# Writing out the loops of a routed-expert kernel, and copying a block's gates out of its row buffer

### What does this kernel compute?

```python
# x: (8, 512, 256); 2 heads of 128, chunks of 128 tokens; 32 experts, TOP_K = 4, inner width 96
sa, ca, ga, sb, cb, gb = (mod[:, 0], mod[:, 1], mod[:, 2], mod[:, 3], mod[:, 4], mod[:, 5])
h = _layernorm(x, axis=-1) * (1 + ca) + sa
x = x + ga * attn(h)          # gated linear attention with a decay and a state over the 4 chunks
h = _layernorm(x, axis=-1) * (1 + cb) + sb
x = x + gb * ffn(h)

# in ffn, with x the 4096 tokens:
logits = x @ router_w.T
probs = jax.nn.softmax(logits.astype(jnp.float32), axis=-1)
rw, sel = jax.lax.top_k(probs, TOP_K)
rw = rw / jnp.sum(rw, axis=-1, keepdims=True)
def body(acc, expert):
    gw, uw, dw, e = expert
    w_tok = jnp.sum(jnp.where(sel == e, rw, 0.0), axis=-1)
    h = jax.nn.silu(x @ gw.T) * (x @ uw.T)
    y = h @ dw.T
    return (acc + w_tok[:, None] * y, None)
```

### What was edited?

Every step of the first stage and every turn of the second is written out on every engine, with constants where loop registers stood. At the start of a block's step ScalarE copies the block's 128 gates from the row buffer to one of 16 columns of a new tile, and the evacuation three steps later takes its scale from there. SyncE now waits for this copy and for VectorE's computation of the destinations (both read the row buffer; both come after the transposes of the block) instead of the evacuation.

```diff
--- before.py
+++ after.py
@@ -173,6 +173,7 @@
         ye = view(shared, ye_at, TURN, D)
         xeT = view(shared, xeT_at, 2, KT, P)
 
+        gates = sa("gates", [P, TURN])
         bqk_sb = sa("bqk_sb", [P, 4])
         bab_sb = sa("bab_sb", [P, 4])
         cT_sb = sa("cT_sb", [P, KT, NB])
@@ -310,6 +311,7 @@
         expert_ready = sem("expert_ready")
         ez_ready = sem("ez_ready")
         gate_rows_ready = sem("gate_rows_ready")
+        gates_kept = sem("gates_kept")
         gb_loaded = sem("gb_loaded")
         gu_done = sem("gu_done")
         h2T_done = sem("h2T_done")
@@ -385,16 +387,8 @@
 
         def steps(eng, body):
 
-
-
-            for s in (0, 1):
-                body(s, s // 2, s % 2, True, s >= 1, False, True)
-            with eng.Fori(1, NB // 2 - 1) as j:
-                for par in range(2):
-                    body(2 * j + par, j, par, True, True, True, True)
-            for s in (NB - 2, NB - 1):
-                body(s, s // 2, s % 2, True, True, True, s < NB - 1)
-            body(NB, NB // 2, 0, False, True, True, False)
+            for s in range(NB + 1):
+                body(s, s // 2, s % 2, s < NB, s >= 1, s >= 2, s < NB - 1)
 
         def wait(eng, sem_, value):
 
@@ -470,7 +464,8 @@
                 for q in range(TURN):
                     if q % SLOTS == 0:
                         found = entries(sp, 0, TURN * j + q, SLOTS, TRASH)
-                    wait(sp, ye_ready, TURN * j + q - SLOTS + 1)
+                    wait(sp, gates_kept, TURN * j + q - SLOTS + 1)
+                    wait(sp, dest_ready, TURN * j + q - SLOTS + 1)
                     sp.dma_start(xe[:, q % SLOTS, :], routed[bass.ds(found[q % SLOTS], P), :])\
                         .then_inc(xe_loaded[q % SLOTS], 16)
             turn(0)
@@ -478,7 +473,7 @@
             sp.wait_ge(table_ready, 4)
             for par in range(2):
                 sp.wait_ge(scattered[par], 16 + 16 * NC * TOP_K * NB // 2)
-            with sp.Fori(2, NTURN) as j:
+            for j in range(2, NTURN):
                 turn(j)
             results_stored(sp, NB - 2)
             for n in range(NLATE, NLATE + NC):
@@ -500,7 +495,7 @@
                         .then_inc(y_stored[q] if at == q else y_once_stored, 16)
             turn(0)
             turn(1)
-            with pool.Fori(2, NTURN) as j:
+            for j in range(2, NTURN):
                 turn(j)
 
         def move_blocks(dve, first_turn, block_table, copy_table):
@@ -581,8 +576,16 @@
                 add_x(n)
 
         def gate_blocks(act, first_turn):
+            def keep_gate(i, q):
+
+                act.wait_ge(xeT_done, i + 1)
+                wait(act, ye_ready, i - TURN + 1)
+                act.activation(gates[:, q % TURN:q % TURN + 1], xe[:, q % SLOTS, D:D + 1], ACT.Copy).then_inc(gates_kept, 1)
+
             def step(i, q, hhT_from=None):
                 p1, p2 = (q - 1) % 2, q % 2
+                if has(i, 0):
+                    keep_gate(i, q)
                 if has(i, 1):
                     act.wait_ge(gu_done, i)
                     wait(act, hh_ready, i - 2)
@@ -593,10 +596,11 @@
                     act.activation(hhT[:, p2, :], bank[hhT_from or 4 + p2][0:I, 0:P], ACT.Copy).then_inc(hhT_evac, 1)
                 if has(i, 3):
 
-                    k3, y3 = (q - 3) % SLOTS, (q - 3) % TURN
+                    y3 = (q - 3) % TURN
+                    act.wait_ge(gates_kept, i - 2)
                     act.wait_ge(ye_done, i - 2)
                     act.wait_ge(dest_ready, i - 2)
-                    act.activation((ye_once if once(i - 3) else ye)[:, y3, :], bank[6 + p1][:, 0:D], ACT.Copy, scale=xe[:, k3, D:D + 1])\
+                    act.activation((ye_once if once(i - 3) else ye)[:, y3, :], bank[6 + p1][:, 0:D], ACT.Copy, scale=gates[:, y3:y3 + 1])\
                         .then_inc(ye_ready, 1)
 
             first_turn(step)
@@ -666,7 +670,7 @@
                 if q == 9:
                     spread_table()
             pe.wait_ge(table_ready, 4)
-            with pe.Fori(2, NTURN) as j:
+            for j in range(2, NTURN):
                 known = []
                 for q in range(TURN):
                     step(TURN * j + q, j, q, known)
@@ -965,6 +969,7 @@
                     s, par = NB + 1, 1
                     normalise_after(s)
                     act.preload_act_table(ACT.Silu)
+                    step(0, 0, 5)
                     step(1, 1, 5)
                     step(2, 2, 5)
                     copy_turned(s, 0)
```

### What did one profiled run look like?

One profiled execution on the slowest core, in us unless ns is written; L12 is line 12 of the kernel. 1 busy time (PEld: TensorE's weight loads), 2 busy tenths in 40 slices (PEclk: granted clock), 3 DMA queues, 4 the chain that ended last, 5 costly groups with the idle time before them and its releaser, 6 DMA issues.

```text
span 539.6 us, 12306 instructions
## 1 busy us (share of the span) xinstructions
PE 452.3 (84%) x2716; PEld 361.8 (67%) x2717; DVE 391.6 (73%) x1460; ACT 297.8 (55%) x951; POOL 329.7 (61%) x330
## 2 busy tenths in 40 slices
PE   3969998987888989654879999599999999999930
PEld 2547666756566757443768988498887778888820
DVE  3546789878898988888588655255557778888797
ACT  1264667755858584624656555266655555555630
POOL 2003203787487887567677777777777766666660
PEclk9999999998999999968789999799999999999975
DMA  8299040717152522396347668466679998996866
GB/s 259 78 276 240 10 142 2 274 61 235 63 207 102 177 89 93 113 241 189 101 150 201 182 195 271 143 187 199 193 249 284 324 311 280 294 275 184 257 205 224
DMA packets 60960, 102.03 MB, mean 189 GB/s; under 512 B 10987, under 2 KB 44792, under 8 KB 60464
## 3 DMA queue, kind: packets, MB, share of 16 engines
q1 hardware_dynamic: 37920, 49.86, 32.9%
q0 software_dynamic: 13888, 33.85, 17.1%
q10 hardware_dynamic: 9104, 17.83, 10.9%
HBM read 59.21 MB, written 46.47 MB: 196 GB/s over the span
## 4 chain that ended last, share of the span: by engine, by line
PE 51%; DVE 18%; DMA 11%; issue 7%; ACT 6%; POOL 5%; POOLq 0%; DVEq 0%; SPq 0%; ACTq 0%
PE bank L645 16%; PE bank L658 10%; DMA shared<-routed_rows 8%; PE bank L636 5%; PE bank L1060 4%; POOL routed_rows L824 3%; ACT shared L917 3%; PE bank L654 3%; PE bank L1093 2%; PE bank L1040 2%; DVE stats L1503 2%; DVE shared L1272 2%; PE bank L1020 2%; DMA x_all<-in_x 1%; PE bank L1048 1%
## 5 line engine op out<-in xcount | busy, mean ns | idle before, releaser
L495 POOL DMA_INDIRECT weighted_rows<-shared x144 | 144.9, 1006 | 57.3 <-issue 37.1
L824 POOL DMA_INDIRECT routed_rows<-rows_mem,slot_u x128 | 131.6, 1028 | 42.3 <-issue 41.4
L645 PE MATMUL bank<-gu_sb,shared 128*128 x640 | 136.2, 336 | 3.3 <-DVE shared L513 2.4
L645 PEld LDWEIGHTS bank<-gu_sb,shared 128*128 128x128 f32 x640 | 102.6, 194 | 7.4 <-issue 6.1
L658 PE MATMUL bank<-shared 96*128 x320 | 98.8, 391 | 0.0
L589 ACT ACTIVATE shared<-bank 128x96 f32<-128x96 f32 x160 | 40.1, 250 | 80.9 <-PE bank L645 74.0
L513 DVE COPY shared<-bank 128x256 f32<-128x256 f32 x160 | 67.4, 421 | 22.8 <-PE bank L636 21.8
L599 ACT ACTIVATE shared<-bank,shared 128x256 f32<-128x256 f32 x144 | 68.1, 473 | 21.9 <-PE bank L658 7.3
L525 DVE TENSOR_TENSOR shared<-bank,shared 128x96 f32<-128x96 f32 x160 | 41.1, 257 | 53.7 <-ACT shared L589 49.9
L636 PE MATMUL bank<-ident,shared 128*128 128x128 f32 x320 | 63.7, 281 | 2.7 <-DMA shared<-routed_rows 2.6
L1060 PE MATMUL bank<-shared 128*128 128x512 f32 x128 | 60.3, 596 | 0.0
(11 more groups left out here) (209 smaller groups left out, 791.4 us busy)
## 6 DMA issues: line engine op xcount, KB each, us to landing
shared<-routed_rows SPq DMA_DIRECT2D x160, 129.0 KB
rows_mem<-weighted_rows ACTq DMA_DIRECT2D x24, 512.0 KB, 5.6
routed_rows<-rows_mem SPq DMA_DIRECT2D x1, 4128.0 KB, 24.7
x_all<-in_x SPq DMA_DIRECT2D x8, 512.0 KB, 6.5
out<-rows_mem ACTq DMA_DIRECT2D x32, 128.0 KB
rows_mem<-weighted_rows SPq DMA_DIRECT2D x8, 512.0 KB, 3.9
gu_sb<-in_gu SPq DMA_DIRECT2D x4, 960.0 KB, 9.9
shared<-in_dw SPq DMA_DIRECT2D x2, 1536.0 KB, 12.8
```

What stands on the lines that cost most here:

```text
L495: pool.indirect_dma_start(out=weighted, out_offset=bass.IndirectOffsetOnAxis(ap=dest[:, at:at + 1].bitcast(U32), axis=0), in_=(ye if at == ...
L645: ins = pe.matmul(bank[2 + p1][:, 0:2 * I], xeT[:, p1, kt, :], gu_sb[:, bass.ds(known[q - 1 + FETCH], 1), kt * 2 * I:(kt + 1) * 2 * I] .re ...
L824: pool.indirect_dma_start(out=routed, out_offset=bass.IndirectOffsetOnAxis(ap=slot_u[:, par, u:u + 1], axis=0), in_=rows[:, par, c, k, :], ...
```

### What were the times without the change?

| | |
|---|---|
| median of 3 runs | 547.56 us (545.62 to 553.16) |
| profiled execution, own time | 542.23 us |
| its span in the trace | 539.6 us |
| TensorE matmul busy | 452.3 us (84%) |
| VectorE busy | 391.6 us (73%) |
| GpSimd busy | 329.7 us (61%) |
| ScalarE busy | 297.8 us (55%) |
| mean granted TensorE clock | 0.95 of full speed |
| 160 loads of a block's rows | 129.0 KB each |

### What was predicted before the run?

GpSimd's decay masks were taken to pace the batches, TensorE with late-loaded rows the blocks. 547.6 - 5.8 (back edge) - 6 (earlier loads) - 1 (unrolled turns) = 534.8 us, nudged to 535.5 us for full DMA; range 527 to 545.

### Faster or slower?

The edit saved 2.6% of the run time.

| | before | after |
|---|---|---|
| median | 547.7 us (545.62 to 553.16, 4 runs) | 531.19 us (530.49 to 534.09, 4 runs) |
| ratio | | 0.974, 95% interval 0.9705 to 0.9775: faster |
| profiled execution, own time / span | 542.23 / 539.6 us | 531.35 / 529.5 us |

More runs of the kernel before, made beside the experiments, gave a median of 546.8 us (19 runs). The profiled execution of before is thus one of its quicker ones: the two spans differ by 10.1 us, the medians by 16.5 us. The ratio compares fast executions alone and is not the quotient of the two medians, which would be 0.970; 0.974 of 546.8 us is 14.2 us less. So the gain is between 10 and 17 us according to how it is taken, and its parts are known no better.

What follows compares the result with a forecast made beforehand.

Steps and rivals of the forecast that it cites:

- faster by over 2%: Whole kernel: the outcome case given chance 0.53, against 0.41 for within 2% and 0.06 for slower.
- term for the batch loop: Attention batches: removing the loop's only back edge, step 32.0 us against 26.2 us, takes 5.8 us off.
- term for the earlier release: Expert blocks: rows loaded sooner win back 6 of 9.5 us of waits before the transposes.
- stall near 340 us: GpSimd's block scatters: a destination waits 7.4 us for an old result store; moves earlier with the batches, itself untouched.
- How much sooner: Expert blocks: a row load starts about two steps sooner, near 2.8 us, above the longest such wait of 1.1 us.
- reserve for a full DMA: Expert blocks: only 6 of 9.5 us taken, and a slightly higher total, because DMA is nearly full (97% busy).
- Written-out turns of blocks: Expert blocks: unrolled turns may save 1 us more.
- strongest way to slower: Code fetched by busy queues stalls TensorE and GpSimd 1 to 2 us a turn, copies delay SiLU: about 560 us; slower 0.06.

### Why was the prediction right, and which of its terms were too small or too large?

The prediction was 535.5 us, with a range of 527 to 545 us and faster by over 2% as the likeliest case. Measured were 531.19 us, ratio 0.974 (0.9705 to 0.9775). The direction and the stages where the time would be won were right. The term for the batch loop was too large and the term for the earlier release too small, so the sum came within 4.3 us of the median partly by luck.

Two stretches of each kernel's trace show where the time went: from GpSimd's mask of the first batch to the end of the stall near 340 us, and from there to TensorE's last matmul.

| kernel | median | to the end of the stall | from there to the last matmul |
|---|---|---|---|
| before | 546.8 us | 303.6 us | 172.8 us |
| only the batch loop written out | 542.6 us | 301.0 us | 173.4 us |
| all loops written out, gates not copied | 539.69 us | 300.6 us | 172.9 us |
| all written out, gates copied, loads held back to the evacuation | 542.9 us | 300.5 us | 173.0 us |
| gates copied and places freed early, all loops kept | 536.93 us | 304.3 us | 167.5 us |
| changed kernel | 531.19 us | 300.8 us | 165.7 us |

The first stretch is shorter wherever the batch loop is written out, the second wherever the places are freed early. The granted clock of the second stretch was 0.99 in all six, so it is no rival there. The traces of before and of the kernel with the loads held back are of executions some 5 us quicker than their medians; what the usual executions of these two lose beyond the table no trace shows.

- **Main cause: the rows of a block are loaded sooner.** The copy of the gates frees a place of the row buffer after the transposes and not after the evacuation three steps later. With one added wait that holds the loads back to the old moment the changed kernel took 542.9 us instead of 531.19 us, so the earlier release is worth 11.7 us in it by the medians, and 7.3 us by the two traces. Added alone to the kernel before, with all loops kept, it brought 546.8 us to 536.93 us, 9.9 us, and 5.3 us in the traces. TensorE's weight loads and matmuls waited 6.9 and 2.6 us for rows before the change, 13.8 and 6.8 us with the loads held back, and not at all after.

- **How much sooner: 2.8 us forecast, 5.3 us measured.** The prediction had a load start about two steps sooner. Pair the issues of the 160 row loads with the transposes of the 160 blocks, in order: between 360 and 400 us a load went out 4.8 us before its transposes in the kernel before (median) and 10.2 us in the kernel after (10.2 us too with the loops kept), so nearly four steps of 1.42 us sooner. Where the transposes had to wait, between 400 and 480 us, they started up to 6.8 us after the issue with the loads held back, which is more than the 4.8 us of lead and less than 10.2.

- **The term of 6 us for the earlier release was reached wrongly and was too small.** The prediction added TensorE's waits for rows, 6.9 us of weight loads and 2.6 us of matmuls, to 9.5 us and took 6 of them, since DMA was nearly full. The sum counts pauses twice. In the kernel before a weight load and its matmul start together, at the end of the same pause:

```profile
420.38 0.20 PEld L636 LDWEIGHTS bank<-ident,shared 128*128 128x128 f32 x2 [1.07 <-DMA shared<-routed_rows]
420.38 0.44 PE L636 MATMUL bank<-ident,shared 128*128 128x128 f32 x2 [0.67 <-DMA shared<-routed_rows]
```

- Nor do such waits price the stage: with all loops written out and no copy they were 12.1 and 6.1 us, and the stretch behind the stall took 172.9 us, as before (172.8). What the release gave was 5.3 to 7.3 us in the traces and 9.9 to 11.7 us by the medians.

- **The reserve for a full DMA was not borne out.** In the slice from 420 to 440 us the DMA engines went from 0.97 busy and 314 GB/s to 1.00 and 336 GB/s, while the matmuls of the gate/up line went from 49 to 56, and no transpose waited for its rows. The lead of a load over its use was the tight thing there, for holding the loads back with the same traffic to move gave 48 matmuls. Some cost may be left: the changed kernel did 54 to 56 of these matmuls in each slice from 400 to 480 us, with DMA at 0.96 to 1.00, and 59 in each from 360 to 400 us, with DMA at 0.67 and 0.76. No run isolates that.

- **The back edge of the batch loop: 5.8 us forecast, 4.2 us there, about 3 us at the end of the stall.** The prediction took the step from batch 2 to 3 (26.2 us) as the normal one and gave all that the step across the back edge had more (32.0 us) to the loop. Written out, that step still takes 28.05 us, and the one from batch 5 to 6 takes 28.63 us, longer than the 26.46 us before: steps differ without any loop. On VectorE 2.68 us stood at the back edge in which it waited for nothing that the profile shows, and 3.58 us in front of a weight load of TensorE; both are gone. Of the 4.4 us of lead at batch 7 only 2.8 us arrived at GpSimd's first block scatter, and 2.7 us did with the batch loop alone written out (542.6 us, ratio 0.9935). The Trainium skill ("Runtime: NRT & Kernel Launch", section "Instruction fetch mechanics") says that a taken branch out of the small window of fetched code must wait for a fetch of the target. By that rule a long loop body pays once a turn; the gap of 2.68 us at the turn, and its absence in written-out code, agree.

- **Why 1.6 us of the batches' lead was lost** between batch 7 and the scatters is not settled. The last GpSimd pause in front of a batch of scatters is 3.14 us in the trace after and 1.75 us before, since VectorE had the slots ready only 2.8 us sooner (254.23 and 257.03 us). It is 3.14 us too with the batch loop alone written out, but 1.74 and 1.78 us in the two other kernels without a batch loop, where batch 7 itself had less lead. What decides between the two no run isolated.

- **The stall near 340 us was forecast to stay, and it stayed.** It ends when GpSimd has come to the scatter of block 32. From the first block scatter to this one 41.3 us pass in all six kernels (41.28 before and after, 41.29 to 41.33 in the four others), 32 times 1.29 us, and TensorE goes on 2.9 us behind it in all six. TensorE reached the stall sooner and waited 7.94 us instead of 5.70 us. So whatever makes the first 48 blocks quicker is given back there; only what moves GpSimd's own start, or what lies behind the stall, reaches the end.

- **Written-out turns of blocks: 1 us forecast, 2.9 us by the medians** (542.6 us with the batches alone written out, 539.69 us with the blocks too). The ratios' intervals overlap, 0.9904 to 0.9965 and 0.985 to 0.9946, so the size is open. Behind the stall the traces have 0.6 us between these two, and 1.8 us between the two kernels with the early release (167.5 and 165.7 us), which fits the forecast better. TensorE's short pauses before the gate/up weights fell from eight to three, 2.6 to 1.0 us, which bears out some of it.

- **The strongest way to slower did not come.** Written-out code was to starve for instructions beside a full DMA. The two instruction queues moved 0.77 MB after and 0.49 MB before, 0.5% and 0.3% of the DMA engines' time, and TensorE's issue pauses became fewer. The copies in front of each SiLU took 196 ns each on a ScalarE busy for 59% of the span. With the loads held back, the kernel with copies took 542.9 us and the one without 539.69 us, so by the medians they could cost up to 3.2 us; behind the stall the two traces took 173.0 and 172.9 us, so there they cost nothing that can be seen.

Writing out the batch loop, then the block loops, then adding the copy and the release takes the medians down by 4.2, 2.9 and 8.5 us. These are steps of one path, so they add up to the 15.6 us from 546.8 to 531.2 us whatever the noise in each; with the release first they are 9.9 us and 5.7 us for all the loops.

### What carries over to other kernels?

When a buffer's place is held only for a last small read (here one column of 258), copy that column out and let the bulk go; look at how long before its use a load can start (here 4.8 us, then 10.2 us), and compare this with the time that one load takes while the DMA engines are busy, rather than with mean bandwidth. Do not add the waits of a weight load and of its matmul, which can be one pause, and do not take a sum of waits for the time to be won. Do not price a loop's back edge by the difference of two steps that may differ anyway; look at the gap on each engine at the turn itself (here 2.68 us on VectorE, where about 3 us were won). And find the next fixed point downstream (here GpSimd at 1.29 us a scatter) before counting a gain of the stage ahead of it.

### What did the runs show of the hardware that was not expected?

- With the DMA engines at 1.00 busy and 336 GB/s over 20 us no transpose waited for its rows, while at 0.94 busy and 296 GB/s, with the loads held back, TensorE did 48 instead of 56 matmuls. A high DMA share was not by itself the limit here.
- GpSimd started 32 indirect scatters of 128 rows in 41.28 to 41.33 us in six different kernels, whatever the loops and the DMA load were.
- At the one back edge of a long loop body VectorE stood 2.68 us and a weight load of TensorE 3.58 us with nothing in the profile to wait for, while the turns of the block loop, 16 blocks each, cost TensorE some 0.3 us each (2.6 us in 8 pauses, 1.0 us in 3 without the loop).
